# Order of the gathered-row splits and two more idle matmuls in a graph-attention and mixture-of-experts layer

### Which function is being tuned?

```python
# x: 2048 x 512, adj: 2048 x 2048; 16 heads of 32; 8 experts, hidden size 1024, two experts for each row
x = x + gnn(layernorm(x), adj)          # graph attention, projection, elu
def ffn(x, Wg, W1, W2, W3):             # called with layernorm(x)
    scores = einsum('bsd,ed->bse', x, Wg)
    topk_scores, topk_idx = top_k(scores, 2)
    gating = sum(one_hot(topk_idx, E) * softmax(topk_scores)[..., None], axis=-2)
    h1 = einsum('bsd,ehd->bseh', x, W1)
    h2 = einsum('bsd,ehd->bseh', x, W2)
    expert_out = einsum('bseh,edh->bsed', silu(h1) * h2, W3)
    return einsum('bse,bsed->bsd', gating, expert_out)
x = x + ffn(layernorm(x))
```

### What was edited?

In VectorE's program `Xe_low(0)` and `Xe_low(1)` stand ahead of `split_lo(4)` and `split_lo(5)`, in place of one behind each. In ScalarE's program `Xe_high(1)` stands ahead of `split_hi(7)`. In TensorE's program one idle matmul stands between the transposes of the two row tiles and one between the two tiles of gate scores. GpSimd's program and the loads are the same.

```diff
@@ VectorE
             look_for_crowd()
+            Xe_low(0)
+            Xe_low(1)
             split_lo(4)
-            Xe_low(0)
             split_lo(5)
-            Xe_low(1)
@@ ScalarE
             split_hi(6)
             Xe_high(0)
+            Xe_high(1)
             split_hi(7)
-            Xe_high(1)
@@ TensorE
             turn_rows(0, acc, x2T_raw)
+            keep_running(1)
             pe.wait_ge(wg_ok, 1)
             pe.wait_ge(x2_ok, 4)
             turn_rows(1, acc, x2T_raw)
             gate_scores(0)
+            keep_running(1)
             gate_scores(1)
             keep_running(3)
```

### What did one profiled run look like?

One profiled execution on the slowest core, in us unless ns is written; L12 is line 12 of the kernel. 1 busy time (PEld: TensorE's weight loads), 2 busy tenths in 40 slices (PEclk: granted clock), 3 DMA queues, 4 the chain that ended last, 5 costly groups with the idle time before them and its releaser, 6 DMA issues.

```text
span 351.5 us, 5876 instructions; the slowest of 8 cores (350.0 to 351.5 us)
## 1 busy us (share of the span) xinstructions
PE 329.0 (94%) x2030; PEld 265.7 (76%) x2030; DVE 299.9 (85%) x520; ACT 255.2 (73%) x488; POOL 130.1 (37%) x147
## 2 busy tenths in 40 slices
PE   7887799999999799999797899999999999999993
PEld 7553699998987588867356788888888888888882
DVE  2869799999999976789977999699899989999842
ACT  2693287959879998993673679498787979697820
POOL 2562358877859888885308400000000000000000
PEclk9998999999999899999969999999999999999998
DMA  6995540000010048603922999969999999999201
GB/s 181 308 318 56 43 44 2 0 17 16 18 32 0 22 135 232 184 0 103 351 85 103 286 346 342 335 241 285 321 329 338 298 329 320 329 324 315 99 0 67
DMA packets 18420, 62.86 MB, mean 179 GB/s; under 512 B 4289, under 2 KB 6353, under 8 KB 18130
## 3 DMA queue, kind: packets, MB, share of 16 engines
q1 hardware_dynamic: 16274, 61.91, 56.0%
q0 software_dynamic: 2112, 0.52, 2.4%
HBM read 63.46 MB, written 0.54 MB: 182 GB/s over the span
## 4 chain that ended last, share of the span: by engine, by line
PE 73%; DVE 11%; ACT 5%; POOL 4%; DMA 3%; issue 2%; SPq 0%; DVEq 0%
PE bank L1382 12%; PE bank L1384 12%; PE bank L1383 12%; PE bank L1438 7%; PE bank L1414 4%; PE bank L1415 4%; PE bank L1416 4%; PE bank L1453 4%; POOL mask L1113 3%; ACT mask L1178 3%; DMA w_seqT<-W_seqT 3%; PE bank L1546 2%; DVE oh L814 2%; PE bank L1519 2%; DVE up_lo L704 2%
## 5 line engine op out<-in xcount | busy, mean ns | idle before, releaser
L704 DVE TENSOR_TENSOR up_lo<-w_raw,up_hi 128x1024 fp32r<-128x1024 f32 x62 | 78.1, 1262 | 4.2 <-ACT up_hi L1194 3.8
L1113 POOL TENSOR_SCALAR mask<-s_bc,s_big 128x256 uint8<-128x256 f32 x90 | 75.3, 836 | 16.8 <-PE bank L1438 9.5
L1178 ACT ACTIVATE mask<-s_bc,s_neg 128x256 fp8e5<-128x256 f32 x166 | 69.4, 496 | 6.8 <-PE bank L1438 5.5
L1194 ACT CAST up_hi<-w_raw 128x1024 fp32r<-128x1024 f32 x64 | 67.6, 1057 | 4.8 <-PE bank L1384 3.8
L1438 PE MATMUL bank<-uv,mask 128*128 128x198 bf16 x512 | 54.1, 251 | 2.9 <-DVE sums L655 2.6
L1438 PEld LDWEIGHTS bank<-uv,mask 128*128 128x128 fp8e5 x512 | 45.2, 98 | 13.6 <-DVE sums L655 3.6
L1382 PE MATMUL bank<-up_hi,Xe_hi 128*128 128x512 f32 x128 | 50.9, 398 | 2.0 <-DVE Xe_lo L821 2.0
L1384 PE MATMUL bank<-up_hi,Xe_lo 128*128 128x512 f32 x128 | 50.4, 394 | 0.0
L1383 PE MATMUL bank<-up_lo,Xe_hi 128*128 128x512 f32 x128 | 50.2, 392 | 0.0
L649 DVE SCALAR_TENSOR_TENSOR mask<-mask,adj 128x256 int32<-128x256 int32 x64 | 33.0, 529 | 9.4 <-POOL mask L1113 9.4
L1195 ACT CAST dn_hi<-w_raw 128x512 fp32r<-128x512 f32 x64 | 40.0, 626 | 0.0
(11 more groups left out here) (217 smaller groups left out, 644.8 us busy)
## 6 DMA issues: line engine op xcount, KB each, us to landing
w_raw<-ffn_w SPq DMA_DIRECT2D x64, 768.0 KB, 7.2
xall<-x SPq DMA_DIRECT2D x4, 512.0 KB, 8.9
xT_raw<-xT SPq DMA_DIRECT2D x2, 1024.0 KB, 15.7
xall<-x SPq DMA_DIRECT2D x2, 1024.0 KB, 21.4
s_bc<-s_rows SPq DMA_DIRECT2D x16, 128.0 KB, 5.0
w_seqT<-W_seqT SPq DMA_DIRECT2D x1, 1024.0 KB, 9.8
w_out<-W_out SPq DMA_DIRECT2D x1, 1024.0 KB
adj<-adjT POOLq DMA_DIRECT2D x4, 128.0 KB, 7.1
```

Of the source, the lines that this page charges most:

```text
L704: nc.vector.tensor_tensor(ul, raw_at(u)[:, 0:WUP], uh.bitcast(F32), ALU.subtract).then_inc(up_lo_ok, 1)
L1113: last = nc.gpsimd.tensor_scalar(mask[:, n % RING, k, :].bitcast(U8), s1_bc[:, h % S1_RING, :], BIG, s2_big[:, BJ * b + k, h:h + 1], ALU.m ...
L1178: last = nc.scalar.activation(mask[:, n % RING, k, :], s1_bc[:, h % S1_RING, :], ACT.Identity, scale=-1.0, bias=s2_neg[:, BJ * b + k, h:h ...
L1194: nc.scalar.copy(uh, raw_at(u)[:, 0:WUP]).then_inc(up_hi_ok, 1)
```

### How fast was the old version?

| what | value |
|---|---|
| time, median of 3 (lowest to highest) | 353.82 us (353.34 to 356.36) |
| the profiled execution, its own time | 353.29 us |
| its span on the slowest core (all cores) | 351.5 us (350.0 to 351.5) |
| busy share: TensorE, VectorE, ScalarE, GpSimd | 94%, 85%, 73%, 37% |
| mean granted TensorE clock, by core | 0.978 to 0.987 |
| ended last: share of the chain by TensorE, VectorE | 73%, 11% |

### What happened to the run time?

The edit cost 0.75% of the run time.

The changed kernel took 357.61 us (median of 4 runs, 354.92 to 385.65) against 354.06 us (353.34 to 356.36). The ratio is 1.0075, 95% interval [1.0041, 1.011]: slower, by 1.5 to 3.9 us. The ratio leaves out the run of 385.65 us, in which cores 4 to 7 show a lower mean clock (0.83 to 0.90) than the others (0.98 to 0.99); the median of the other three is 356.61 us.

A forecast was written before the change was run, and what follows sets the result against it. The prediction took TensorE to bound the kernel from about 198 us to the end, after waiting for VectorE and GpSimd. Its terms +0.4, +0.2 and -0.5 summed to +0.1 us, giving 353.9 us, range 352.3 to 355.4 us.

The forecast's parts named there:

- sum of +0.1 us for the change: Whole kernel: +0.4 us for splits, +0.2 us for idle matmuls, -0.5 us for the clock held on the slowest core.
- The gain at the first pair: On TensorE, the wait at 189.99 goes and the first pair ends about 1.8 us earlier, lost again in VectorE's wait.
- +0.4 us for the splits: On VectorE, split 5 waits for most of GpSimd's 2.40 us up_lo; one_hots end about 0.4 us later than 197.77.
- +0.2 us for the idle matmuls: On TensorE, where the clock is full, the added idle matmuls fill a gap and delay the gate scores about 0.2 us.
- -0.5 us for a clock held at the gate scores: On TensorE, idle matmuls holding the clock bring back up to 1 us on halved cores, perhaps 0.5 on the slowest.
- the gap near 197 us: TensorE's longer gap near 197 us halves the clock once more, claimed only within the 357.5 us case, chance 0.05.
- rival case: At gate scores clock halves, each idle matmul costs 1.8 us; longer gap near 197 us halves again: 357.5 us, chance 0.05.

### Why was the prediction wrong?

The prediction was 353.9 us, at most 355.4 us, with a sum of +0.1 us for the change. The kernel took 357.61 us, and 1.0075 times as long as before.

**The main cause.** The change made the kernel slower because it leaves TensorE idle for 2.3 us, instead of 0.94 us, ahead of the second turn of the hidden rows (the matmuls that transpose VectorE's second product). VectorE's chain of four one_hots and that product starts 0.9 us later, held up by GpSimd's splits, and ends 0.4 us later (its one_hots take 4.83 us instead of 5.33), while TensorE is done earlier with what stands ahead of the turn. Behind that longer wait TensorE's clock falls from 2.4 to 1.2 GHz for about 3.5 us on some cores (2 of 8 in the profiled run of the changed kernel, 6 of 8 with the order of the splits changed alone). A core that falls takes 1.5 us more to the end, and the slowest core sets the time. With idle matmuls put into that wait, and nothing else touched, no core fell, and the ratio to the kernel before was 1.0009 (12 runs, the highest 355.50 us) in place of 1.0075.

**The gain at the first pair: right, and right in where it is lost.** The prediction had the first pair of weight units ending about 1.8 us earlier on TensorE and the first product of VectorE nonetheless 0.9 us later, because VectorE's splits of units 4 and 5 would wait for GpSimd. Counted from the first transpose of the second norm, on core 0 of both kernels, ScalarE's `act_s` behind that pair begins 1.6 us earlier (16.42 against 18.00 us; 1.8 us earlier, at 16.2, with the order of the splits changed alone), and the product comes 0.9 us later (19.31 against 18.42 us). The two splits take 5.38 us; with GpSimd held back until they were done they took 2.35 us. That the product also stands at the predicted 193.0 us on the clock of the slowest core (192.98 us) is luck, since the cores reach the norm at different times. The Trainium skill, "SBUF — State Buffer", section "Who interferes with whom", says that a VectorE instruction with two inputs in SBUF contends with a GpSimd instruction that reads SBUF, and that the port pair they share is an exclusive lock. These numbers agree, as does the gathered rows' rest split, whose one input is in PSUM: it takes 0.69 us beside GpSimd, and GpSimd's dn_lo beside it 1.27 us each.

**+0.4 us for the splits and +0.2 us for the idle matmuls: the first too large, the second right.** The second turn of the hidden rows comes 0.2 us later with the idle matmuls alone (25.08 to 25.11 us behind the norm's first transpose, against 24.90), 0.2 us later with the order of the splits alone (25.08 to 25.11), and 0.4 us later with both (25.28). The 0.6 us of the sum were 0.4 us, and 0.3 us of that is left at the end.

**-0.5 us for a clock held at the gate scores: mechanism right, credit too large.** With the idle matmuls no core was at half clock there, in the four kernels profiled with them; without them 4 of 8 were in the kernel before and 5 of 8 with the order of the splits changed alone. But most of those lost nothing by it, since TensorE's three idle matmuls ended as VectorE came. Only a core at half clock through all three of them lost about 1 us (178.8 against 177.8 us from the second norm to the end). The kernel before with the two idle matmuls alone took 0.9998 times as long as without them.

**The step that failed.** The prediction ended its sum where the one_hot instructions end, and took the longer idle time of TensorE ahead of that point to cost only those tenths. It had the gap near 197 us halving the clock only as a part of a rival case, tied to a fall at the gate scores, for which it gave 5%. The second fall needs no first one. On the cores that fell behind the 2.3 us wait in the changed kernel the gate scores ran at full clock. The missing term was +1.5 us on at least one core. With the 0.3 us left of the rest that makes 1.8 us, a ratio of 1.005, where the sum had +0.1 us. That the rival case's 357.5 us lies near the measured 357.61 us is luck: it charged 1.8 us for each added idle matmul, and in the changed kernel they ran at full clock, in 1.0 and 1.1 us.

**What stays open.** The measured ratio of 1.0075 stands for 2.7 us. The 1.8 us explained are inside its interval (1.5 to 3.9 us), and the order of the splits alone gave 1.0051 in more runs. Whether the rest is spread between executions (three runs stand behind that ratio) or another cost was not settled. Why some cores fall behind the same wait and others do not is open too. One of the four runs, at 358.61 us, was long on most of its cores and has no profile.

### What carries over to other kernels?

Making the first matmul earlier does not help when a later instruction on the same chain is tied to another engine. Here it turned a wait of 0.94 us into one of 2.3 us, and such a wait of TensorE costs its own length and then perhaps a clock at half speed behind it. So follow a reordering to the next point at which TensorE waits, compare the length of that wait with the waits after which the clock has stayed up in the same trace, and count the fall on the slowest of all cores, not on the typical one. When VectorE and GpSimd do two-input work out of SBUF at the same time, add up their times instead of overlapping them (two splits took 5.38 us beside GpSimd, 2.35 us without it), and look at what each new order makes wait.

### What did the runs show of the hardware?

- The same wait does not always bring the same clock. Behind 2.30 to 2.34 us of idle time 8 of 16 cores fell to 1.2 GHz (2 of 8 in the changed kernel, 6 of 8 with the splits alone). Behind 0.93 to 0.98 us none of 16 did (kernel before, idle matmuls alone). Behind 0.58 to 0.61 us (wait filled) and behind 1.16 to 1.28 us twice (GpSimd held back) none of 8 did. The Trainium skill, "TensorE: Matmul & The Clock Gate", section "What's actually happening", names only two levels, 1.2 and 2.4 GHz. The rows here agree: whole stretches show a granted clock of 0.50 or 1.00.
- A fall lasts about 3.5 us here, although TensorE is busy all through it (199 to 202 us on core 0 after), and costs 1.5 us of time: on core 0 TensorE takes 6.80 us from the second turn to the third, on core 1, which kept its clock, 5.34 us.
- The four one_hot instructions took 1.12 us without GpSimd and 4.83 to 5.57 us beside its splits, while GpSimd's up_lo and dn_lo beside them took 2.40 and 1.29 us, as elsewhere in the trace (2.40 and 1.27 us). In that pairing VectorE alone pays. On core 6 of the kernel before one one_hot gives way to the next near 192.8, 194.1 and 196.4 us and the last ends at 197.77, and GpSimd's instructions end at 192.83, 194.07, 196.43 and 197.69 us. It looks as if each got in where one of them ends; this was not tested by itself.
